# Context keys, values and joined keys computed in six scan steps instead of in the second half of self-attention, the joined keys kept in DRAM, and the second gate one product later

## What was changed

The four context products (keys and values, two halves each) and the two for the joined keys move to scan steps 0 to 5, one in each, in PSUM banks of the projections, ahead of the reduction of piece 8; ScalarE takes each out in the step after. Keys wait in X and XN, values in a tile of their own, the joined keys in the tiles of Wq1 and Wk1, from which they are stored to DRAM after the seventh spread. Then Wq1, Wk1 and Wv1 are loaded. Wo1 and the joined keys are loaded at the start of the attention phase. Their weights come after the first three spreads. On VectorE `drive(U, 3)` and `gate(U - 1, 1)` change places.

```diff
+NCTX = 6
+CTXW = HALF * B * SC
+
+
+def mamba_phase(nc, H, X, XN, vec, eye, ones, ctxT, wq, wk, wv, vT, big, dram):
...
+        kT = [t[:].rearrange("p b s -> p (b s)") for t in (X, XN)]
+        gT = (wq, wk)
+
+        def ctx_outs(c):
+
+            return min(c, 4) + 2 * max(c - 4, 0)
...
-                elif f + 1 == L:
+                if f == 0:
+                    sp.dma_start(wq[0:CD, :], dram["wk2"]).then_inc(wk2_in, 16)
+                if f == 1:
+                    sp.dma_start(wk[0:CD, :], dram["wv2"]).then_inc(wv2_in, 16)
+                if f == 2:
+                    sp.dma_start(wv[:], dram["wq2"]).then_inc(wq2_in, 16)
+                if f == STEPS - 2:
+                    for part in range(2):
+                        sp.wait_ge(ctx_out, ctx_outs(5 + part))
+                        sp.dma_start(dram["g"][part], gT[part][:]).then_inc(g_stored, 16)
+                    sp.wait_ge(g_stored, 16 * 2)
                     for dst, src in dram["later"]:
                         sp.dma_start(dst, src).then_inc(later_in, 16)
...
+            def context_out(c):
+
+                act.wait_ge(ctx_done, c + 1)
+                if c < 2:
+                    nc.scalar.activation(kT[c], psP[0][:], ACT.Copy, scale=QSCALE).then_inc(ctx_out, 1)
+                elif c < 4:
+                    nc.scalar.activation(vT[:, (c - 2) * CTXW:(c - 1) * CTXW], psP[0][:], ACT.Copy).then_inc(ctx_out, 1)
+                else:
+                    dst = gT[c - 4][:].rearrange("p (b a e s) -> p a b e s", b=B, a=HALF, e=2)
+                    for e in range(2):
+                        nc.scalar.activation(dst[:, :, :, e, :], psP[e][:].rearrange("p (a b s) -> p a b s", b=B, s=SC),
+                                             ACT.Copy).then_inc(ctx_out, 1)
...
-                for i in (3, 5, 6, 2, 7, 8):
+                for i in (3, 5, 6):
+                    decay(U, i)
+                if 1 <= U <= NCTX:
+                    context_out(U - 1)
+                for i in (2, 7, 8):
...
                 scan(U, 1)
                 if U > 0:
+                    drive(U, 3)
                     gate(U - 1, 1)
-                if U > 0:
-                    drive(U, 3)
...
+            def context(c):
+
+                pe.wait_ge(proj_evac, (c + 2) * NU)
+                pe.wait_ge((wk2_in, wv2_in, wq2_in)[c // 2], 16)
+                if c >= 4:
+                    pe.wait_ge(ctx_out, ctx_outs(2))
+                for i in range(HALF):
+                    cols = slice((c % 2 * HALF + i) * P, (c % 2 * HALF + i + 1) * P)
+                    out = slice(i * B * SC, (i + 1) * B * SC)
+                    if c < 4:
+                        last = nc.tensor.matmul(psP[0][:, out], (wq, wk)[c // 2][0:CD, cols], ctxT[:], start=True, stop=True)
+                    else:
+                        for e in range(2):
+                            half = slice(e * DH, (e + 1) * DH)
+                            last = nc.tensor.matmul(psP[e][:, out], wv[half, cols], kT[c - 4][half, out],
+                                                    start=True, stop=True)
+                last.then_inc(ctx_done, 1)
+
             def rms(f):
                 bank = use(f, U_RMS)
+                if 2 <= f <= NCTX + 1:
+
+                    pe.wait_ge(ctx_out, ctx_outs(f - 1))
...
                 if h == 0:
 
                     pe.wait_ge(proj_evac, min(U + 2, STEPS) * NU)
+                    if 4 <= U < NCTX:
+
+                        pe.wait_ge(ctx_out, ctx_outs(U + 1))
...
                     for i in range(3, NP - 2):
+                        if i == NG + 2 and U < NCTX:
+                            context(U)
                         reduce(U, i)
...
-                if h == HEADS:
-
+                if h == HEADS + 9:
                     pe.wait_ge(kv_evac, 8)
                     pe.wait_ge(ca_in, 16 * len(load[0]))
-                    context_kv(wk2, 0, bR)
-                    context_kv(wk2, 1, bW)
-                if h == HEADS + 2:
-                    pe.wait_ge(ctx_act, 1)
-                    context_kv(wv2, 0, bR)
-                    pe.wait_ge(ctx_act, 2)
-                    context_kv(wv2, 1, bW)
-                if h == HEADS + 5:
-                    pe.wait_ge(ctx_dve, 2)
-                    context_g(0)
-                if h == HEADS + 7:
-                    pe.wait_ge(ctx_act, 4)
-                    context_g(1)
-                if h == HEADS + 9:
-                    pe.wait_ge(ctx_act, 6)
                     output(0)
...
-                if h == HEADS + 3:
-                    keys_out(0)
-                    keys_out(1)
-                if h == HEADS + 8:
-                    g_out(0)
-                if h == HEADS + 10:
-                    g_out(1)
...
-                if h == HEADS + 4:
-                    values_out(0)
-                    values_out(1)
...
+        vT = sb("vT", [P, PAIRS, B * SC])
         big = sb("big", [P, L * 2 * DI + L * DC * DI])
-        later = [(vec[:], ins["vec"]), (wq1[:], ins["wq1"]), (wk1[:], ins["wk1"]), (wv1[:], ins["wv1"]),
-                 (wo1[:], ins["wo1"])]
+        later = [(vec[:], ins["vec"]), (wq1[:], ins["wq1"]), (wk1[:], ins["wk1"]), (wv1[:], ins["wv1"])]
 
         bc = nc.dram_tensor("bc_rows", (STEPS, 2 * NS, T), fp32).ap()
-        dram = dict({k: ins[k] for k in ("eye", "ones", "ctxT", "pre_w1", "pre_w2", "xT", "ip", "xp", "dtw",
-                                         "op", "al", "ch")}, cw=ins["cw"].rearrange("a k e -> a (k e)"), later=later, bc=bc)
-        mamba_phase(nc, H, X, XN, vec, eye, ones, ctxT, wq1, wk1, big, dram)
-
-        wq2, wo2 = (sb(n, [P, PAIRS, P]) for n in ("wq2", "wo2"))
-        wk2, wv2 = (sb(n, [CD, INNER]) for n in ("wk2", "wv2"))
+        g = nc.dram_tensor("g_rows", (2, P, 2 * CTXW), fp32).ap()
+        dram = dict({k: ins[k] for k in ("wk2", "wv2", "eye", "ones", "ctxT", "pre_w1", "pre_w2", "xT", "ip", "xp", "dtw",
+                                         "op", "al", "ch")}, cw=ins["cw"].rearrange("a k e -> a (k e)"), later=later, bc=bc, g=g,
+                    wq2=ins["wq2"].rearrange("p a d -> p (a d)"))
+        mamba_phase(nc, H, X, XN, vec, eye, ones, ctxT, wq1, wk1, wv1, vT[:].rearrange("p a s -> p (a s)"), big, dram)
+
+        wo1, wo2 = (sb(n, [P, PAIRS, P]) for n in ("wo1", "wo2"))
+        G = sb("G", [P, B, PAIRS, 2, SC])
         wp = sb("wp", [P, 2 * FFI])
         wf = sb("wf", [P, FC, P])
-        load = ([(wk2[:], ins["wk2"]), (wv2[:], ins["wv2"]), (wq2[:], ins["wq2"]), (wo2[:], ins["wo2"])],
+        load = ([(wo1[:], ins["wo1"])] +
+                [(G[:, :, part * HALF:(part + 1) * HALF].rearrange("p b a e s -> p b (a e s)"),
+                  g[part].rearrange("p (b x) -> p b x", b=B)) for part in range(2)] + [(wo2[:], ins["wo2"])],
```

More of the change, by code:

```diff
@@ L85, in heads_of_first @@
             big[:, 2 * n:3 * n].rearrange("p (t e) -> p t e", e=INNER))
-def mamba_phase(nc, H, X, XN, vec, eye, ones, ctxT, wq, wk, big, dram):
+NCTX = 6
+CTXW = HALF * B * SC
+def mamba_phase(nc, H, X, XN, vec, eye, ones, ctxT, wq, wk, wv, vT, big, dram):
     ctx = ExitStack()
@@ L156, in mamba_phase @@
         heads_done, heads_evac = sem("heads_done"), sem("heads_evac")
+        wk2_in, wv2_in, wq2_in = sem("wk2_in"), sem("wv2_in"), sem("wq2_in")
+        ctx_done, ctx_out, g_stored = sem("ctx_done"), sem("ctx_out"), sem("g_stored")
         block = ctx.enter_context(nc.Block())
@@ L863, in _, with attention_phase @@
             out_proj(STEPS - 1, 1)
-def attention_phase(nc, H, X, XN, eye, ones, ctxT, vec, wq, wk, wv, wo, big, load, ca, ff, out):
+def attention_phase(nc, H, X, XN, eye, ones, vec, wq, wk, wv, big, load, ca, ff, out):
     ctx = ExitStack()
@@ L883, in bank @@
             return ctx.enter_context(nc.psum_tensor("at_" + name, [P, BANK], fp32))
-        wq2, wk2, wv2, wo2 = ca
+        wo, G, vT, wo2 = ca
         wp, wf = ff
@@ L896, in attention_phase @@
         oT = sb("oT", [P, 2, PAIRS, S])
-        kT, vT = sb("kT", [P, PAIRS, B * SC]), sb("vT", [P, PAIRS, B * SC])
-        G = sb("G", [P, B, PAIRS, 2, SC])
         VW = sb("VW", [P, B, PAIRS, P])
@@ L941, in vw_act @@
         def vw_act(r):
-            return 7 + r + max(r - 1, 0)
+            return 1 + r + max(r - 1, 0)
         def vw_dve(r):
-            return 3 + min(r, 1)
+            return 1 + min(r, 1)
         def gate_bank(b, two):
@@ L1087, in output @@
                 last.then_inc(wo_done, 1)
[L1089 to L1104, removed]
             def context_vw(r):
@@ L1131, in cscores @@
                     pe.wait_ge(xn_ready, ln(1, b) + 1)
-                    pe.wait_ge(ctx_act, 6)
+                    pe.wait_ge(ca_in, 16 * len(load[0]))
                 nc.tensor.matmul(bS[n % 2][:], XN[:, b, t * P:(t + 1) * P],
@@ L1339, in first_values_out @@
                                      ACT.Copy).then_inc(values_evac, 1)
[L1341 to L1350, removed]
             def vw_out(r):
-                act.wait_ge(ctx_done, 7 + r)
```

(21 more changed lines are left out.)

## What the kernel has to compute

```python
# B = 16, S = 256, 128 channels; ctx is [16, 64, 96]
h = concat([silu(ctx @ pre_w1) @ pre_w2, x], axis=1)
for l in range(4):
    h = h + mamba_block(rmsnorm(h, norm_w[l]), ...)      # 256 channels x 16 states, scan over 320
x = rmsnorm(h, final_norm_w)[:, 64:]
x = _attn(_ln(x, g1, b1), _ln(x, g1, b1), Wq1, Wk1, Wv1, Wo1, bo1) + x   # 16 heads of 64
x = _attn(_ln(x, g2, b2), ctx, Wq2, Wk2, Wv2, Wo2, bo2) + x
x = _geglu_ff(_ln(x, g3, b3), Wp, bp, Wf, bf) + x
```

## Where the time went without the edit

| what | value |
|---|---|
| median of 3 runs | 422.85 us (422.18 to 422.87) |
| the profiled execution: its time, its span | 422.84 us, 421.0 us |
| spans of the 8 cores | 419.4 to 421.0 us |
| busy, share of the span: TensorE, VectorE, ScalarE, GpSimd | 90%, 82%, 65%, 69% |
| scan phase, 125 to 160 us: busy of 35 us, TensorE, VectorE, ScalarE, GpSimd | 32.73, 34.81, 27.24, 35.00 |
| attention, 340 to 360 us: busy of 20 us, the same engines | 18.31, 12.79, 12.48, 9.33 |
| chain that ended last, share of the span on TensorE, VectorE | 24%, 4% |
| one step of the scan phase (scans at 126.23 and 158.02 us) | 31.8 us |
| gate (L530) and product (L560) at 130.54 and 130.95 us | 0.49, 1.16 us |
| copy of 128x512 from PSUM on VectorE (L1480), mean | 0.686 us |
| transposes of one head (L1062), scores of two heads (L1050) | 0.66, 1.13 us |
| product with the values, two heads (L1078) | 1.08 us |

### Its profile

The page is one execution under the profiler, slowest core; times in us unless marked ns, Lnnn a source line. Parts: engine busy times, 40 slices in busy tenths (PEclk is TensorE's granted clock), DMA queues, the critical chain, the costliest instruction groups (busy, mean ns, idle before and its releaser), DMA issues. The chain is left out here.

```text
span 421.0 us, 5315 instructions; the slowest of 8 cores (419.4 to 421.0 us)
## 1 busy us (share of the span) xinstructions
PE 379.0 (90%) x1654; PEld 249.6 (59%) x1654; DVE 344.1 (82%) x376; ACT 274.1 (65%) x634; POOL 290.8 (69%) x190
## 2 busy tenths in 40 slices
PE   8985998998998998998998987898999999988996
PEld 4543565665665665665665665685566666646675
DVE  2269999999999999999999999993657856567814
ACT  4498398498498498498498588443664447435543
POOL 2057899998999999999999999682433434413300
PEclk9965999999999999999999998999999999999999
DMA  5178098079199598088089088003400000000000
GB/s 115 30 189 256 5 249 267 6 180 301 43 223 271 207 210 288 7 223 276 4 191 259 6 213 235 2 0 84 167 0 2 0 2 2 0 2 0 2 0 25
DMA packets 21787, 47.82 MB, mean 114 GB/s; under 512 B 3032, under 2 KB 11836, under 8 KB 21760
## 3 DMA queue, kind: packets, MB, share of 16 engines
q1 hardware_dynamic: 21760, 47.50, 41.0%
HBM read 46.90 MB, written 0.59 MB: 113 GB/s over the span
## 5 line engine op out<-in xcount | busy, mean ns | idle before, releaser
L298 POOL TENSOR_TENSOR hs<-hs,Cb 128x960 f32<-128x960 f32 (+1 forms) x96 | 180.3, 1901 | 14.2 <-DVE hs L580 12.8
L762 PE MATMUL psY<-hs,eye 128*128 128x320 f32 (+1 forms) x512 | 141.8, 427 | 0.0
L580 DVE TENSOR_TENSOR_SCAN hs<-dA,psB 128x960 f32<-128x960 f32 (+1 forms) x72 | 130.4, 1837 | 0.1
L762 PEld LDWEIGHTS psY<-hs,eye 128*128 128x128 f32 x512 | 97.8, 193 | 37.7 <-issue 3.4
L426 ACT ACTIVATE dA<-dt,A 128x319 f32<-128x319 f32 x184 | 86.3, 546 | 0.0
L560 DVE TENSOR_TENSOR psB<-Bb,psV 128x960 f32<-128x960 f32 (+1 forms) x70 | 67.7, 996 | 0.2
L975 POOL TENSOR_TENSOR pr<-pr,rinv 128x512 f32<-128x512 f32 x32 | 33.3, 1042 | 47.3 <-DVE rinv L1474 47.3
L286 POOL TENSOR_TENSOR dB<-Bb,dtu 128x960 f32<-128x960 f32 x24 | 53.2, 2215 | 2.3 <-DMA Bb<-bc_rows 2.3
L580 DVE TENSOR_TENSOR_SCAN hs<-psB,dB 128x960 f32<-128x960 f32 x24 | 51.6, 2148 | 0.0
L1327 ACT ACTIVATE pr<-at_S,nmax 128x256 f32<-128x256 f32 x64 | 29.7, 472 | 19.5 <-DVE nmax L1468 19.5
L708 PE MATMUL psP<-xn,big 128*128 128x320 f32 x128 | 36.5, 437 | 4.2 <-issue 4.2
(11 more groups left out here) (194 smaller groups left out, 525.6 us busy)
## 6 DMA issues: line engine op xcount, KB each, us to landing
Bb<-bc_rows SPq DMA_DIRECT2D x38, 480.0 KB, 8.4
Cb<-bc_rows SPq DMA_DIRECT2D x30, 480.0 KB, 12.2
Cb<-bc_rows SPq DMA_DIRECT2D x10, 384.0 KB, 10.3
Bb<-bc_rows SPq DMA_DIRECT2D x7, 160.0 KB, 9.3
big<-in_ip SPq DMA_DIRECT2D x8, 128.0 KB, 4.0
wq<-in_wq SPq DMA_DIRECT2D x2, 512.0 KB, 10.4
wo<-in_wo SPq DMA_DIRECT2D x2, 512.0 KB, 12.1
Cb<-bc_rows SPq DMA_DIRECT2D x6, 160.0 KB, 13.1
```

The source lines that it names most:

```text
L298: nc.gpsimd.tensor_tensor(hs[:, r, 0:n, t0:], hs[:, r, 0:n, t0:], Cb[:, U % 2, n0:n0 + n, t0:], ALU.mult).then_inc(z_done, 1)
L580: nc.vector.tensor_tensor_scan(hs[:, (U * NP + i) % HRING, 0:n].rearrange("p n t -> p (n t)"), decays, drive, 0.0, ALU.mult, ALU.add).then ...
L762: last = nc.tensor.matmul(psY[:, t0:T], eye[:], hs[:, (U * NP + i) % HRING, m, t0:], start=False, stop=(n0 + m == NS - 1))
```

## On the chip

Faster: a run takes 0.94% less time than it did.

The changed kernel takes 418.92 us (median) against 422.71 us before; the ratio is 0.9906, 95% interval 0.9893 to 0.992, so 3.4 to 4.5 us faster. The ratio is formed from fast executions alone; one of the four of the changed kernel took 459.63 us, with four cores at a granted clock of 0.86 to 0.91. The profiled execution took 418.95 us with a span of 417.2 us on its slowest core, number 2; the other cores lie between 414.8 and 416.6 us.

A forecast was written before the change was run, and what follows sets the result against it. TensorE was taken to bound attention (6.1 us removed, 4.6 back, 0.4 lost later: 4.2 us faster), VectorE and GpSimd the scan phase (0.2 us slower). Predicted 418.9 us, range 416.6 to 421.8.

The forecast's parts named there:

- The attention phase gains: Attention phase: 6.1 us of TensorE products leave; a loop of 3.8 to 4.2 us paces each pair; net 4.2 us faster.
- The 0.4 us that later pairs were to lose: Attention phase: 0.4 us of the 4.6 us gain on four pairs given back for slack the later pairs lose.
- TensorE and ScalarE have gaps that take 1 us of context work a step: Scan phase: both engines have room; ScalarE idles 0.60 us where the new copy, about 0.7 us, stands.
- A gate that no longer waits for its last sum gives about 0.1 us a step back: Scan phase, exchanged gate: no longer waiting for its last sum returns about 0.1 us a step.
- The arithmetic of the prediction on its price: Scan phase: gate 1.1 us later, norm about 0.55; piece 4's decay ends at 137.0 us, its scan wants it at 136.96.
- The scan phase 0.2 us slower: Scan phase, where VectorE and GpSimd are full: the moved context work and later gate cost 0.2 us overall.
- The loads have moved into stretches where the DMA queues are nearly idle: DMA queues: moved loads meet little traffic; joined keys' store and reload land long before use; no separate size given.
- The rival, slower by 0.7 us in each of seven steps by a wait for the decay of piece 4,: Scan phase: VectorE waits 4.9 us in all, attention gains only 3.5 us, time 424.3 us; chance of slower 0.12.

## Review

### Why the time came out as predicted, and which steps did not

The kernel got faster because six products left the second half of self-attention, which became 5.5 us shorter on every core by it, and because the scan phase takes them nearly for free: the four for keys and values cost nothing there and the two for the joined keys 0.9 us together. The measured 418.9 us is the predicted time, and the direction and the main term are right. But two terms were too small, the gain in attention (4.2 us forecast) and the loss in the scan phase (0.2 us forecast). That they cancelled to the tenth is luck. The exchanged gate was misread.

- **The attention phase gains (right in mechanism, too small).** The prediction had 6.1 us of TensorE work leave the pairs of heads (the starts in the timeline give 6.0), of which 4.2 would come back, because scores, maximum, reciprocal, GpSimd and transposes form a loop of 3.8 to 4.2 us a pair. This is the main cause of the measured gain: four pairs took 15.2 us instead of 20.6, 5.4 us less. The loop is there, but it runs at 3.76 us, just below the range given. With 2.1 us of extra products put on TensorE beside these pairs they lost 0.5 us, so TensorE does not pace them; and with the attention phase changed and the scan phase left alone the kernel took 416.7 us, 6.0 us (4.8 to 7.2) faster than before. The copies of the six results left VectorE and ScalarE in this phase too, and no run separates them from the products. TensorE's waits for GpSimd over the four pairs did not shrink, though (1.7 us before, 1.9 after), so nothing of the gain shows up as a shorter wait. The 0.4 us that later pairs were to lose did not occur: the next pair with its output projection took 6.8 us in both kernels, and the one after it 3.7.
- **"TensorE and ScalarE have gaps that take 1 us of context work a step" (wrong for TensorE).** The busy share of TensorE, 32.73 of 35 us, seemed to leave room. But the gaps lie elsewhere in the step. Between the two gates of a step, VectorE's products with the summed states, TensorE ran 34 products without a gap (9.25 us), and the last of them ended just as VectorE wanted its sum; 0.9 us put among them delayed the second gate by 0.9 us. The Trainium skill, page "Perfetto Trace Analysis", section "Identifying the Most-Contended Engine", says that the busy share of matmuls is not a good measure of how close a kernel is to roofline, because pipelined matmuls look smaller in the trace. No run here tests that; here the share of 94% misled in another way, as it showed neither the run without a gap nor who waited at its end. For ScalarE the gap was there: the copy of a key or value product took 0.57 us where ScalarE had idled 0.60 us.
- **"A gate that no longer waits for its last sum gives about 0.1 us a step back" (mis-sized).** The exchange of the gate and the product is what makes the context work nearly free: with it undone, and all else kept, the kernel took 423.2 us, as slow as before, and VectorE waited 0.9 to 1.0 us at the gate in each key and value step and 1.4 us in each joined-key step. It is worth 4.5 us in this kernel. The arithmetic of the prediction on its price was right: the later gate moved the norm and the decay behind it (that of piece 4) up to the scan that needs it and no further (on core 0 the decay ended at 136.18 us and the scan began at 136.31), and the key and value steps take 31.80 us against 31.79.
- **The scan phase 0.2 us slower (too small).** The prediction treated all six products alike. The two joined-key products (1.16 us each) are more than the exchanged product of 1.07 us covers: the gate comes 0.20 us later and the scan of piece 4 another 0.23 us, in each of two steps. All eight cores lost 0.8 to 1.0 us between the sixth normalisation and the attention phase; with the joined-key products left out of the scan phase (and the store of the joined keys with them) six of eight cores had it back, while with the store alone left out none had.
- **"The loads have moved into stretches where the DMA queues are nearly idle" (wrong in one place).** The program waits 10 us for the stores of the joined keys, and the loads then stand ahead of the last spread, whose first B row is issued 5.9 us after its store instead of 1.5 us. The Trainium skill, page "DMA: Bandwidth & Descriptors", section "Queues, rings and completion order", says that each DMA engine consumes descriptors in ring order. The store of the rows, issued behind the loads, landed after 5.9 us, which fits, and 1.5 us in the kernel before. In the last step GpSimd then waited for C rows and, on core 2, VectorE for B rows, and cores 2, 3 and 6 lost 2.0, 1.3 and 0.6 us in the profiled execution; in the kernel before no core waited. In device time this is not resolved: with the loads moved behind the spread the kernel took 419.0 us and without the store 418.3, and both intervals hold the changed kernel's time.
- **The rival, slower by 0.7 us in each of seven steps by a wait for the decay of piece 4,** did not come about as it was put: that wait is 0.23 us, in two steps. A loss of that size does exist earlier in the step, at the gate, where the exchange takes it away.

Not settled: how the 2.0 us between the kernel with attention alone changed and the full change divide. 0.9 us is the joined-key steps by the traces. Late B and C rows account for the rest on single cores, but rows came late on one core of the kernel with attention alone changed, too (GpSimd waited 0.73 us for C rows there, and that core took 1.5 us longer from the sixth normalisation to the attention phase). The ratios' intervals, up to 1.2 us either way, are too wide to divide it.

### What to carry to other kernels

Work taken off the engine that paces a loop comes back only down to the next limit of that loop: count the round trip through all engines and not the work removed. Before moving work into an engine's spare time, look at the run between two consumers and not at the busy share: a run without a gap passes every added product on to whoever waits at its end. If the waiting engine has an independent instruction as long as the added work, put that ahead of the wait; here one swap of two lines decides between 3.8 us gained and nothing. Before putting loads ahead of small transfers that a step waits for, look at every core and not at the slowest alone: here three of eight lost 0.6 to 2.0 us to late rows.

### What the runs showed of the hardware

- A copy of 128x512 from PSUM on ScalarE takes 0.57 us into a contiguous tile, and two into the strided pattern of the joined keys take 1.05 us together. In the key and value steps the single copy cost nothing (31.80 us a step against 31.79): it stands where ScalarE had idled 0.60 us.
- Measured from each core's own first instruction, the cores of one launch start the second normalisation up to 1.3 us apart (38.6 to 39.9 us), and which core ends last changes from run to run; compare stretches between two events on the same core, not the spans of the slowest.
- 1 MB of stores to DRAM from SBUF, with a wait for them, held up the loads behind for 10 us (issue of the second store at 225.59 us, next load at 236.04); the two stores landed 10.1 and 10.4 us after their issue.
- One VectorE instruction (`scalar_tensor_tensor`, 128x256, fp32) took between 0.46 and 2.08 us on the eight cores of one execution. On core 3 it started at 262.21 us, 0.01 us behind a GpSimd product of 1.81 us, and took 2.08 us; on core 6 it started 0.64 us behind such a product and took 1.44 us. In both it ended about 0.3 us after the product.
